# ScalarE's operations in a gated graph convolution: one per batch of five pairs instead of two

**Profiler page.** The page is one execution under the profiler, slowest core; times in us unless marked ns, Lnnn a source line. Parts: engine busy times, 40 slices in busy tenths (PEclk is TensorE's granted clock), DMA queues, the critical chain, the costliest instruction groups (busy, mean ns, idle before and its releaser), DMA issues. The chain is left out here.

```text
span 1561.2 us, 27730 instructions
## 1 busy us (share of the span) xinstructions
PE 1296.9 (83%) x5915; PEld 640.1 (41%) x5915; DVE 1079.7 (69%) x3210; ACT 669.6 (43%) x944; POOL 985.5 (63%) x877
## 2 busy tenths in 40 slices
PE   1399999999999899999999999999835888710999
PEld 1333333333333333333333333333315777710666
DVE  7157667776777577777767667677555999857782
ACT  0134334433443333444344334433319999323662
POOL 5377777777777777777777777777416989710000
PEclk9999999999999999999999999999867999955888
DMA  1245545554555455555545545555348998011000
GB/s 55 78 118 137 131 115 137 137 132 115 136 134 131 112 133 123 130 137 137 130 115 137 131 117 135 137 130 128 82 164 309 308 301 301 9 43 41 3 8 12
DMA packets 246297, 197.86 MB, mean 127 GB/s; under 512 B 185520, under 2 KB 193367, under 8 KB 239847
## 3 DMA queue, kind: packets, MB, share of 16 engines
q1 hardware_dynamic: 191303, 117.74, 27.1%
q10 hardware_dynamic: 29088, 52.97, 11.0%
q0 software_dynamic: 25856, 26.53, 9.2%
HBM read 140.14 MB, written 56.99 MB: 126 GB/s over the span
## 5 line engine op out<-in xcount | busy, mean ns | idle before, releaser
L436 POOL DMA_INDIRECT Z<-h_tab,idx x808 | 799.5, 989 | 276.9 <-issue 262.7
L582 PE MATMUL ps_tot<-hot_t,B_win 64*128 64x512 f32 x404 | 388.3, 1092 | 0.0
L470 DVE TENSOR_SCALAR hot_key<-iota_key,key 128x800 bf16<-128x800 int16 x808 | 357.4, 442 | 0.0
L619 PE MATMUL ps_cnt<-hot_key,hot_lo 128*128 128x416 bf16 (+1 forms) x1616 | 331.8, 365 | 0.0
L619 PEld LDWEIGHTS ps_cnt<-hot_key,hot_lo 128*128 128x128 bf16 x1616 | 162.9, 106 | 301.5 <-issue 215.6
L542 ACT ACTIVATE ZT<-ps_z 128x512 f32<-128x512 f32 x202 | 110.1, 594 | 373.7 <-PE ps_z L589 356.1
L594 PE MATMUL ps_tot<-ZT,w_edge 128*128 128x512 f32 x404 | 206.5, 635 | 39.3 <-ACT ZT L542 38.9
L497 DVE BATCH_NORM_STATS2 stats<-tot 128x512 f32 (+1 forms) x200 | 138.4, 692 | 128.6 <-ACT tot L557 126.5
L557 ACT ACTIVATE tot<-ps_tot 128x512 f32<-128x512 f32 x202 | 120.7, 597 | 235.1 <-PE ps_tot L582 235.1
L469 DVE TENSOR_SCALAR hot_lo<-iota_lo,lo_f 128x128 bf16<-128x128 int16 x808 | 219.6, 272 | 2.2
L549 ACT ACTIVATE count<-ps_cnt 128x416 f32 (+1 forms) x404 | 183.7, 509 | 80.1 <-DVE ps_cnt L482 58.2
(11 more groups left out here) (166 smaller groups left out, 938.4 us busy)
## 6 DMA issues: line engine op xcount, KB each, us to landing
total_d<-tot ACTq DMA_DIRECT2D x202, 256.0 KB
ring<-total_d SPq DMA_DIRECT2D x50, 1024.0 KB, 5.4
Z<-in_edge_attr SPq DMA_DIRECT2D x201, 128.0 KB
d_row<-in_dst SPq DMA_DIRECT2D x100, 256.0 KB
Z<-h_tab,idx POOLq DMA_INDIRECT x808
B_win<-b_tab SPq DMA_DIRECT2D x101, 32.0 KB
idx<-in_src SPq DMA_DIRECT2D x100, 4.0 KB
dst_at<-in_dst SPq DMA_DIRECT2D x100, 4.0 KB
```

What stands on the lines that cost most here:

```text
L436: pool.indirect_dma_start(Z[:, u, s, 0:F], None, h_tab[:, :], bass.IndirectOffsetOnAxis(ap=idx[:, u, s:s + 1], axis=0)).then_inc(gathered[ ...
L470: done = nc.vector.tensor_scalar(hot_key[:, h, s, :], iota_key[:, :], key[:, u, 1, 4 * h + s:4 * h + s + 1], None, ALU.is_equal)
L582: return nc.tensor.matmul(ps_tot[h][:, :], B_win[:, place, :], edges, start=False, stop=stop)
L619: last = nc.tensor.matmul(ps_cnt[h][k][:, :, :], hot_lo[:, h, s, :], hot_key[:, h, s, a0 * WINH:b0 * WINH], start=(s == 0), stop=(s == 3))
```

**Old kernel.**

- device time, median of 3 (lowest to highest): 1561.64 us (1557.21 to 1567.02)
- the profiled execution's own time / its span: 1563.13 / 1561.2 us
- busy: TensorE / VectorE / ScalarE / GpSimd: 1296.9 / 1079.7 / 669.6 / 985.5 us
- second pass, GpSimd's multiplies (L976) x51: 159.0 us busy, 27.6 idle before them
- of that idle time, ended by Ln (L939): 24.0 us
- second pass, first activation to last multiply: 1170.96 to 1355.7 us

**Reference program.**

```python
# x (3125, 64); 103125 edges sorted by dst; edge_attr (103125, 64)
h = relu(layernorm(x))
total = batch_norm(concat([h[src], h[dst], edge_attr]) @ W_full + b_full)   # over all edges, 128 columns
filter_fea, core_fea = split(total, 2, axis=1)
msg = sigmoid(filter_fea) * softplus(core_fea)
x = x + softplus(h + batch_norm(segment_sum(msg, dst)))
# a second, smaller layer follows: relu(layernorm(x)) @ W, normed by degrees, summed over edges
```

**Patch.** ScalarE takes each batch of five pairs in a single operation; `members` is the list of (first pair, count) over which `sigmoids` and `softplus` loop. An operation waits for the loads of all its pairs, and signals all of them when it ends. The single last group keeps an operation of its own.

```diff
@@ -909,7 +909,7 @@
                 @block.scalar
                 def _(a):
                     def batch(k, n):
-                        members = [(k, 2), (k + 2, BATCH - 2)]
+                        members = [(k, BATCH)]
                         return members + ([(PAIRS, 1)] if k + BATCH == PAIRS else [])
```

**Estimate beforehand.** A loop between ScalarE, GpSimd and the loads was taken to set the pace: +15.4 us for four rounds, +1.9 for the first, 1 to 2 for the last half round, sum +18 to +19; 1580 us predicted, range 1572 to 1586.

**Outcome.** The kernel now needs 1.4% more time.

The changed kernel took 1583.89 us, median of four runs (1581.44 to 1586.39), against 1562.76 us for the kernel before in the same comparison: a ratio of 1.0137, with a 95% interval of 1.0101 to 1.0174. It is slower, by 21.1 us in the medians. The profiled execution took 1586.39 us with a span of 1584.5 us.

A forecast was written before the change was run, and what follows sets the result against it.

The forecast's parts named there:

- a loop of loads, ScalarE and GpSimd sets the pace: Where the change acts, no engine alone sets the pace; ring slots come free for loading only behind GpSimd's multiplies.
- there is one loop, through the first batch of a round: Second pass: GpSimd's first five multiplies, loads, Sigmoid, table load, Exps, Ln, GpSimd again; a round of 34.94 us.
- +1.7 us for Sigmoid: Sigmoid of the first two pairs, which ran while later loads were on the way, now stands behind them: +1.7 us.
- +2.35 for Ln: GpSimd must wait for Ln of five pairs, about 4.4 us instead of 2.06: +2.35 a round.
- -0.2 for Exp: Exp on five pairs at once gains 0.2 us a round.
- +3.85 us for each of four rounds: Sigmoid, Exp and Ln together lengthen each of four rounds by 3.85 us: +15.4.
- +1.9 for the first start of GpSimd: In the first round everything has been loaded, so only Ln's delay counts: about +1.9 us.
- +1 to 2 for the last half round: The single last pair's load, freed by a later multiply, holds ScalarE back about 1 to 2 us more.
- GpSimd might win back the time by running faster after its pauses: Two microseconds back for each of the later fives of multiplies on the loop would leave about 1571 us.
- What the larger operation saves: ScalarE's own saving, 0.3 us of 4.94 per pair of operations, falls into time in which it waits for loads.

**Why the prediction was right in its number, and wrong about its loop.**

The second pass (sigmoid, softplus, product and sums over all edges) goes in five rounds of two batches, each batch of five pairs in its own half of a ring of ten slots.

**The cause.** The second pass became 20.5 us longer (195.6 to 216.0), because each batch of five pairs is now handed over in one piece: ScalarE starts an operation only when all five loads have landed, and GpSimd starts a batch only when all five pairs are done. It is the grain of the waits and signals, not the size of the operations: with operations of two and three pairs again, but waits and signals for all five, the kernel took 1588.22 us, ratio 1.0188 to the kernel before. With Sigmoid and Ln back in two operations, each with its own waits and signals, it took 1564.94 us, ratio 1.0023.

**That a loop of loads, ScalarE and GpSimd sets the pace,** and no engine alone, was right. GpSimd's idle time ahead of its multiplies rose from 27.6 to 56.2 us, while ScalarE's busy time fell from 669.6 to 663.8.

**That there is one loop, through the first batch of a round,** was the step that failed. There are two, one for each batch, and in the changed kernel they are equally long, 37.6 and 37.7 us in the rounds read: 22.2 us from GpSimd's start to the next operation on the reloaded slots and 15.4 us on ScalarE in the first (Sigmoid, table load, Exp, Ln), 22.3 and 15.4 in the second (Exp, Ln, table load, Sigmoid). The forecast for the whole change came out nearly right, since the loop that it priced pays for the change in full; that the loop it left out was no longer than that one was luck. A forecast for a part of the change would have missed: with the first batches alone back in two operations, a single loop would have given about 1568 us, and the kernel took 1583.55, with a second pass of 215.2 us. With the second batches alone back it took 1582.19 us, with a second pass of 215.7: neither half alone brings the time back.

**The prices that the prediction gave to single operations** (+1.7 us for Sigmoid, +2.35 for Ln, -0.2 for Exp in a round) hold on the first loop only. An operation counts by its place in a loop: at the head, splitting lets two pairs run while three load; at the end, it lets GpSimd start after two; in the middle it brings nothing (Exp in the first loop held ScalarE for 4.84 us in two operations and 4.75 in one). Sigmoid is head of the first loop and end of the second, Ln is the end of the first only, Exp the head of the second only. Undone one by one, Ln alone gave back 2.9 of the 20.5 us, Sigmoid alone 11.8, both 16.8. The remaining 3.7 are Exp's by subtraction, as only Exp was then still whole; the prediction had Exp as a small gain.

**The sizes.** The prediction's sum had +3.85 us for each of four rounds, 15.4 together, +1.9 for the first start of GpSimd and +1 to 2 for the last half round. From one start of the first batch to the next, the four rounds together gave +13.9 us (136.6 to 150.5). ScalarE's share of a round grew by 4.2 us (11.2 to 15.4) and not 3.85: Ln of five pairs held GpSimd for 4.64 us (1261.23 to 1265.87), not 4.4, and Exp gained 0.1, not 0.2. The share from GpSimd's start to the next Sigmoid fell by 0.7 us on average, which was not in the sum. The first start came 2.8 us later, not 1.9, of which 0.63 was a wait for the first five loads, which the prediction took to have landed. The last half round cost 3.2 us, not 1 to 2: the whole Exp waited 2.55 us for its loads and the single last group's Exp another 1.51, and then the whole Sigmoid stood ahead of GpSimd. The stretch behind GpSimd's last start added 0.5 us. 2.8 + 13.9 + 3.2 + 0.5 is 20.4, against the forecast's 18 to 19.

**That GpSimd might win back the time by running faster after its pauses,** which the prediction named as the strongest way to no loss, was half right: its multiplies took 148.2 us instead of 159.0. But a slot comes free behind TensorE's transposes, not behind the multiply. In a round before, the fifth pair's transposes began 16.07 us after GpSimd's start (1252.61 to 1268.68). In the changed kernel it was 15.04 us in a round whose first five multiplies took 14.63 (1265.87 to 1280.91), and 16.34 us in the round ahead of it (1227.49 to 1243.83), although there they took only 12.64. So the shorter blocks of five moved the loads by 1 us at most. The timeline of TensorE in the changed kernel, transposes of the first, second and fifth pair of the batch from 1265.87:

```profile
1268.26 1.97 PE L991 MATMUL ps_m<-ident,ring 128*128 128x128 f32 x8 [3.60 <-POOL ring L976]
...
1272.60 1.05 PE L991 MATMUL ps_m<-ident,ring 128*128 128x128 f32 x8
...
1280.91 1.04 PE L991 MATMUL ps_m<-ident,ring 128*128 128x128 f32 x8
```

**What the larger operation saves** is as small as forecast: 4.66 us for five pairs where two operations took 4.94. The Trainium skill, page "ScalarE: Activation LUTs", section "What ACT_TABLE_LOAD costs", gives a fixed part for each activation beside 0.833 ns an element, and an overlap of about 93 ns between neighbours. An estimate by its figures (186 ns, two pointer operands of 93 each) is 4.64 us for the 5,120 elements, and the trace, with 4.66, agrees. Apart from the 0.1 us a round of Exp, the saving fell into time in which ScalarE waited for loads.

**What to carry to other kernels.**

Joining operations on an engine that waits in a loop saves its fixed cost (here 0.28 us an operation), and gives up the overlap of the first part's work with the last part's load and the early start of whoever takes the result (here 1.7 and 2.6 us). Before putting a price on one wait, write down every loop that passes through the engine, batch by batch, with its length: where two are equally long, undoing one shows almost nothing, and the wait merely turns up in front of the other batch. Split the operation that stands at the head or end of the most loops; here Sigmoid alone was worth more than half, 11.8 of the 20.5 us.

**What the runs showed of the hardware that was not expected.**

After some pauses TensorE ran at half its clock. The windows of the changed kernel around the restart of a batch (columns: busy time and count of TensorE, its weight loads, VectorE, ScalarE, GpSimd; granted clock; DMA share; GB/s):

```profile
1262.60:1264.60 2.00, 2.00 (x32) 1.92 (x32) 1.79 (x4) 2.00 (x1) 0.00 (x0) 1.00 0.96 258
1268.30:1270.20 1.90, 1.90 (x10) 1.90 (x11) 1.68 (x2) 1.90 (x1) 1.90 (x1) 0.50 0.00 0
...
1272.60:1276.00 3.40, 3.40 (x49) 3.40 (x48) 2.85 (x4) 3.40 (x1) 3.40 (x2) 1.00 0.86 292
```

Here TensorE waited 3.60 us for GpSimd and then ran at a granted clock of 0.50 (1.2 GHz) before it was back at 1.00 (2.4 GHz); the eight transposes of a pair took 1.97 us instead of 1.05. The length of the pause alone doesn't tell: behind a wait of 2.37 us in the kernel before the granted clock stayed at 1.00 and the transposes took 1.09, but behind one of 2.38 us in the kernel with only Exp whole it was 0.56 and they took 1.82. The windows of these two, in this order:

```profile
1256.00:1257.00 1.00, 0.94 (x9) 0.94 (x10) 1.00 (x1) 1.00 (x2) 1.00 (x2) 1.00 0.02 8
```

```profile
1304.96:1306.50 1.54, 1.54 (x8) 1.54 (x9) 1.54 (x2) 1.53 (x2) 1.54 (x1) 0.56 0.00 0
```

The first transposes of such a batch are slower by this, but that it made the second pass longer is not shown: the next operation on a batch's slots waits for the load behind the fifth pair's transposes, and in this round these came 15.04 us after GpSimd's start, against 16.07 in a round before.

GpSimd and VectorE slow each other down here. The timeline of VectorE in the changed kernel, its one-hot build (L882, two inputs):

```profile
1226.42 1.21 DVE L882 TENSOR_TENSOR hot<-iota_w,rel_all 128x1024 f32<-128x1024 f32 x1
...
1266.44 2.85 DVE L882 TENSOR_TENSOR hot<-iota_w,rel_all 128x1024 f32<-128x1024 f32 x1
...
1273.28 1.65 DVE L882 TENSOR_TENSOR hot<-iota_w,rel_all 128x1024 f32<-128x1024 f32 x1
```

It took 1.21 us with GpSimd idle but for the last 0.14 us, and mostly about 1.65 us while GpSimd was multiplying; where a multiply had begun shortly before it, as at 1266.44, it took 2.85. GpSimd's multiplies of a pair come in two lengths as well, about 2.35 and 3.1 to 3.4 us. The long ones, 41 of fifty in the kernel before and 30 in the changed one, all began while a one-hot build was running; of the short ones, 9 and 20, none did but for one that overlapped the last 0.14 us. The Trainium skill, page "GPSIMD Engine Reference", section "8. Key points", says that GpSimd shares its interfaces to SBUF with VectorE and contends with VectorE's instructions of two SBUF inputs. The trace agrees. By these counts it is why GpSimd's multiplies became shorter when the pauses grew: 11 more short ones, each about 1 us shorter, account for the 10.8 us.
